# Two-layer graph network: the node rows are turned one chunk sooner, through two tables in DRAM

## The diff under test

The DRAM table becomes two, used in turn. `turn_h` is split into `store_turned` and `load_hT`. In list n, `prepare` and `add_agg` take chunk n + 3 in place of n + 2, `turn_squares` takes n + 2 in place of n + 1, and the norms are picked for n + 4. `store(n)` issues the fetch of chunk n + 3 first, right after the output's store, and the store of turned chunk n + 4 last. On VectorE `finish` moves behind the second `hT_low`, so that `out_ready` also says that `hT_f` is free. List 0 does chunk 2 in addition.

```diff
--- before.py
+++ after.py
@@ -51,7 +51,7 @@
     x1_table = nc.dram_tensor("x1_table", (N + DUMP_ROWS, D), F32, kind="Internal").ap()
     agg_table = nc.dram_tensor("agg_table", (N + DUMP_ROWS, D), F32, kind="Internal").ap()
 
-    hT_table = nc.dram_tensor("hT_table", (D, CHUNK), F32, kind="Internal").ap()
+    hT_table = nc.dram_tensor("hT_table", (2, D, CHUNK), F32, kind="Internal").ap()
 
     def full_chunks(table):
         return table[0:FULL_CHUNKS * CHUNK, :].rearrange("(c p j) d -> c p (j d)", p=P, j=ROWS)
@@ -379,6 +379,10 @@
 
             return following(*following(n, s, k))
 
+        def third_next(n, s, k):
+
+            return following(*after_next(n, s, k))
+
         def quarters(i):
 
             pair = ps_a[:, 2 * (i % 2):2 * (i % 2) + 2, :].rearrange("p t (v x) -> p (t v) x", v=2)
@@ -524,47 +528,60 @@
                 for rows, parts, bands in band_rows(x1_table, n):
                     sp.dma_start(x1_out[s % 2][parts, bands, :], rows).then_inc(x1_out_loaded[s % 2], 16)
 
-            def turn_h(n):
+            def store_turned(n, s):
 
                 columns = width(n) // BANDS
                 sp.wait_ge(turned_ready, n + 1)
-                by_band = hT_table.rearrange("(c e) t -> e c t", e=SQUARE)
+                by_band = hT_table[s % 2].rearrange("(c e) t -> e c t", e=SQUARE)
                 for a in range(BANDS):
                     rows = h_turned[a * SQUARE:(a + 1) * SQUARE, :].rearrange("e (c t) -> e c t", c=CB)
                     sp.dma_start(by_band[:, :, a * columns:(a + 1) * columns], rows[:, :, 0:columns]).then_inc(hT_stored, 16)
+
+            def load_hT(n, s):
+
                 sp.wait_ge(hT_stored, 16 * BANDS * n + 16 * BANDS)
                 sp.dma_start(hT_f[:, 0:KB * width(n)].rearrange("p (k t) -> p k t", k=KB),
-                             hT_table[:, 0:width(n)].rearrange("(k p) t -> p k t", p=P)).then_inc(hT_loaded, 16)
+                             hT_table[s % 2, :, 0:width(n)].rearrange("(k p) t -> p k t", p=P)).then_inc(hT_loaded, 16)
 
             def store(n, s, k):
 
                 sp.wait_ge(out_ready, n + 1)
                 for rows, parts, bands in band_rows(out, n):
                     sp.dma_start(rows, out_sb[s % 2][parts, bands, :]).then_inc(out_stored[s % 2], 16)
+                if has(n, 3):
+                    load_hT(n + 3, s + 3)
                 if has(n, 2):
                     load_x1_out(n + 2, s)
-                if has(n, 5):
-                    sp.wait_ge(h_ready, n + 4)
-                    load_main(n + 5, s + 5)
-                if has(n, 3):
-                    turn_h(n + 3)
+                if has(n, 6):
+                    sp.wait_ge(h_ready, n + 5)
+                    load_main(n + 6, s + 6)
+                if has(n, 4):
+                    store_turned(n + 4, s)
                 sp.wait_ge(out_stored[s % 2], 16 * ROWS * turn_of(s, k) + moved_rows(n))
                 sp.sem_inc(out_retired, 1)
 
             load_main(0, 0)
             load_main(1, 1)
-            turn_h(0)
+            store_turned(0, 0)
+            load_hT(0, 0)
             load_x1_out(0, 0)
             load_x1_out(1, 1)
             for n in (2, 3):
                 sp.wait_ge(h_ready, n - 1)
                 load_main(n, n)
-            turn_h(1)
+            store_turned(1, 1)
+            sp.wait_ge(hT_lo_ready, 2)
+            load_hT(1, 1)
             sp.wait_ge(h_ready, 3)
             load_main(4, 4)
-            turn_h(2)
+            store_turned(2, 2)
+            sp.wait_ge(hT_lo_ready, 4)
+            load_hT(2, 2)
+            sp.wait_ge(h_ready, 4)
+            load_main(5, 5)
+            store_turned(3, 3)
             store(0, 0, 0)
-            STORE_PASSES = (CHUNKS - 1 - 5 - 1) // LOADS
+            STORE_PASSES = (CHUNKS - 1 - 6 - 1) // LOADS
             with sp.Fori(0, STORE_PASSES) as i:
                 for u in range(1, LOADS + 1):
                     store(LOADS * i + u, u % LOADS, i + u // LOADS)
@@ -666,8 +683,8 @@
             def main(n, s, k):
                 if has(n, 1):
                     mix_h(n + 1, after=n)
-                if has(n, 3):
-                    pick_norm(n + 3, (s + 1) % 2)
+                if has(n, 4):
+                    pick_norm(n + 4, s % 2)
 
             def pick_norm(c, s):
 
@@ -691,6 +708,8 @@
             pool.wait_ge(ln_ready, 1)
             pick_norm(2, 0)
             mix_h(0)
+            pool.wait_ge(ln_ready, 2)
+            pick_norm(3, 1)
             main_schedule(pool, main)
 
 
@@ -887,11 +906,14 @@
                 if not first:
                     relu_hidden(n - 1, 6)
                 take_p1_p5(n, 0)
+                if first:
+                    prepare(*after_next(n, s, k), 0)
+                    prepare(*after_next(n, s, k), 1)
                 if not first:
                     hidden_high(n - 1, 6)
                     relu_hidden(n - 1, 7)
-                if has(n, 2):
-                    prepare(*after_next(n, s, k), 0)
+                if not first and has(n, 3):
+                    prepare(*third_next(n, s, k), 0)
                 if not first:
                     hidden_high(n - 1, 7)
                 take_p1_p5(n, 1)
@@ -910,8 +932,10 @@
                 relu_hidden(n, 4)
                 if has(n, 1):
                     take_mixed(n + 1, s + 1)
-                if has(n, 2):
-                    prepare(*after_next(n, s, k), 1)
+                if first:
+                    prepare(*third_next(n, s, k), 0)
+                if has(n, 3):
+                    prepare(*third_next(n, s, k), 1)
                 hidden_high(n, 4)
                 relu_hidden(n, 5)
                 hidden_high(n, 5)
@@ -1331,14 +1355,17 @@
             def main(n, s, k):
 
                 first = is_first(n)
-                if has(n, 1):
-                    turn_squares(n + 1)
+                if not first and has(n, 2):
+                    turn_squares(n + 2)
                 add_p5_to_u2(n, 0)
                 if not first:
                     hidden_low(n - 1, 6)
                 add_p5_to_u3(n, 0)
                 if not first:
                     hidden_low(n - 1, 7)
+                if first:
+                    add_agg(*after_next(n, s, k))
+                    turn_squares(n + 2)
                 add_p5_to_u2(n, 1)
                 hidden_low(n, 0)
                 add_p5_to_u3(n, 1)
@@ -1354,16 +1381,17 @@
                 if has(n, 1):
                     hT_low(n + 1, s + 1, False)
                 add_p5_to_u2(n, 3)
+                if has(n, 1):
+                    hT_low(n + 1, s + 1, True)
                 if not first:
                     finish(*preceding(n, s, k))
-                if has(n, 1):
-                    hT_low(n + 1, s + 1, True)
                 hidden_low(n, 4)
                 add_p5_to_u3(n, 3)
-                if has(n, 2):
-                    add_agg(*after_next(n, s, k))
+                if has(n, 3):
+                    add_agg(*third_next(n, s, k))
                 hidden_low(n, 5)
             add_agg(1, 1, 0)
+            turn_squares(1)
             main_schedule(dve, main, loop=lambda passes, body: looped(passes, 2 * LOADS, body))
             end = CHUNKS - 1, (CHUNKS - 1) % LOADS, (CHUNKS - 1) // LOADS
             hidden_low(CHUNKS - 1, MB - 2)
```

## The program it belongs to

```python
h = jnp.maximum(_layernorm(x, axis=-1), 0.0)
x = x + _L0_gnn_ref(h, L0_gnn_W, src, dst, edge_weight)   # first layer, 25000 edges
h = jnp.maximum(_layernorm(x, axis=-1), 0.0)
x = x + _L1_gnn_ref(h, edge_index, W1, b1, gamma, beta, W2, b2)

def _L1_gnn_ref(x, edge_index, W1, b1, gamma, beta, W2, b2):
    src, dst = (edge_index[0], edge_index[1])
    agg = jax.ops.segment_sum(x[src], dst, num_segments=x.shape[0])
    h = agg + x
    h1 = h @ W1 + b1
    mean = jnp.mean(h1, axis=0)
    var = jnp.mean(jnp.square(h1 - mean), axis=0)
    h1 = (h1 - mean) * jax.lax.rsqrt(var + BN_EPS) * gamma + beta
    h1 = jax.nn.relu(h1)
    return jax.nn.relu(h1 @ W2 + b2)
```

## Baseline

| | before |
|---|---|
| time, median of three | 3850.86 us |
| the profiled execution, time and span | 3851.82 us, 3850.0 us |
| TensorE matmul busy | 3359.1 us, 87% |
| VectorE busy | 2733.5 us, 71% |
| ScalarE busy | 2367.5 us, 61% |
| GpSimd busy | 1650.6 us, 43% |
| TensorE matmul busy, 2000 to 2400 us | 390.69 of 400 us |
| ScalarE busy in the same stretch | 300.41 of 400 us |
| granted TensorE clock in it | 1.00 |

### Profiler output for the unedited kernel

How to read it: one execution, slowest core, us unless ns; L and a number is a source line. 1 busy time by engine, 2 the same in 40 slices (tenths; PEclk the granted TensorE clock), 3 DMA queues, 4 the chain that set the end, 5 groups by cost and what they waited for, 6 DMA issues and landing times.

```text
span 3850.0 us, 70798 instructions
## 1 busy us (share of the span) xinstructions
PE 3359.1 (87%) x20654; PEld 3014.3 (78%) x20654; DVE 2733.5 (71%) x5839; ACT 2367.5 (61%) x4317; POOL 1650.6 (43%) x1483
## 2 busy tenths in 40 slices
PE   0378887578777779999999999999999999999999
PEld 0367887467666667778998898899998998999888
DVE  0356665476655569967877878778787787787786
ACT  0255555223222369967777777777777777777776
POOL 6667777688888744412222222222222222222220
PEclk9888889788888889989999999999999999999999
DMA  9988887577777789954454554554545545445443
GB/s 338 333 209 192 191 192 139 137 159 166 159 159 153 162 297 376 379 161 137 140 149 136 146 146 135 150 143 138 150 136 145 149 133 150 142 138 151 136 139 81
DMA packets 404374, 671.15 MB, mean 174 GB/s; under 512 B 46037, under 2 KB 297840, under 8 KB 398368
## 3 DMA queue, kind: packets, MB, share of 16 engines
q1 hardware_dynamic: 327952, 566.70, 46.9%
q0 software_dynamic: 75264, 102.81, 15.6%
q10 hardware_dynamic: 1072, 0.76, 0.1%
HBM read 464.03 MB, written 257.28 MB: 187 GB/s over the span
## 4 chain that ended last, share of the span: by engine, by line
PE 25%; POOL 25%; DMA 21%; issue 13%; DVE 7%; SPq 4%; ACT 4%; DVEq 0%; POOLq 0%; ACTq 0%
PE ps_a L1513 10%; DMA hT_table<-h_rows 8%; POOL x_table L614 7%; POOL agg_table L614 7%; PE ps_b L1551 6%; DMA late<-hT_table 5%; DMA x_table<-in_x 4%; POOL edge_tiles L604 4%; PE ps_b L1552 3%; SPq L534 3%; PE ps_a L1473 3%; PE ps_a L1475 2%; DMA x_table<-edge_tiles,scatter_now 2%; POOL late L664 2%; POOL late L662 2%
## 5 line engine op out<-in xcount | busy, mean ns | idle before, releaser
L1551 PE MATMUL ps_b<-w_hl,late_r 128*128 128x512 f32 x3136 | 1167.2, 398 | 0.0
L1513 PE MATMUL ps_a<-late_r,w_hi 128*128 128x256 f32 x5488 | 1055.1, 285 | 48.7 <-ACT hid_rows L867 36.8
L1513 PEld LDWEIGHTS ps_a<-late_r,w_hi 128*128 128x128 f32 x5488 | 848.8, 190 | 135.7 <-ACT hid_rows L867 53.3
L1552 PE MATMUL ps_b<-w_hl,late_r 128*128 128x256 f32 x3136 | 881.0, 281 | 0.0
L659 POOL TENSOR_TENSOR late<-late 128x256 f32<-128x256 f32 x98 | 77.0, 786 | 1647.3 <-DMA late<-hT_table 1542.1
L1513 PE MATMUL ps_a<-late_r,w_lo 128*128 128x256 f32 x2744 | 777.3, 283 | 0.0
L867 ACT ACTIVATE hid_rows<-ps_a,bn_bias,bn_scale 128x512 f32<-128x512 f32 (+1 forms) x784 | 608.1, 776 | 82.0 <-PE ps_a L1513 54.8
L1551 PEld LDWEIGHTS ps_b<-w_hl,late_r 128*128 128x128 f32 x3136 | 591.0, 188 | 80.8
L1302 DVE SCALAR_TENSOR_TENSOR late_r<-hid_rows,late_r 128x512 fp32r<-128x512 f32 (+1 forms) x784 | 587.9, 757 | 50.6 <-ACT late_r L876 40.8
L1552 PEld LDWEIGHTS ps_b<-w_hl,late_r 128*128 128x128 f32 x3136 | 592.9, 189 | 0.0
L1513 PEld LDWEIGHTS ps_a<-late_r,w_lo 128*128 128x128 f32 x2744 | 523.0, 191 | 0.0
(11 more groups left out here) (143 smaller groups left out, 5882.6 us busy)
## 6 DMA issues: line engine op xcount, KB each, us to landing
x_rows<-x_table SPq DMA_DIRECT2D x291, 512.0 KB, 4.4
late<-agg_table SPq DMA_DIRECT2D x194, 512.0 KB, 5.4
x_table<-in_x SPq DMA_DIRECT2D x10, 5000.0 KB, 33.2
agg_table<-zeros SPq DMA_DIRECT2D x40, 1250.0 KB
hT_table<-h_rows SPq DMA_DIRECT2D x388, 128.0 KB, 4.7
late<-hT_table SPq DMA_DIRECT2D x97, 512.0 KB, 3.6
x_rows<-x_table SPq DMA_DIRECT2D x388, 128.0 KB, 2.9
out<-zeros SPq DMA_DIRECT2D x388, 128.0 KB, 2.2
```

The costliest lines, as they stand in the source:

```text
L1513: ins = pe.matmul(quarters(i)[:, to, 0:half], w_part[:, weight, i, :], h_part[s % 2][:, cols], start=(first and t == 0), stop=(t == len(te ...
L1551: pe.matmul(ps_b[0:p, a, :], hid_hi[m % 4][:, at:at + p], w2, start=(m == 0), stop=(m == MB - 1), skip_group_check=True)
L1552: ins = pe.matmul(ps_b[0:p, a, 0:D], hid_lo[m % 4][:, at:at + p], w2[:, 0:D], start=False, stop=(m == MB - 1), skip_group_check=True)
```

## Expected

The prediction took TensorE to set the node chunks' pace, with gaps from ScalarE's in-order waits. It summed 3850.9 - 56 (steady gain) + 5 (first chunk) = 3800 us, 8 in 10 between 3765 and 3846 us.

## Timing with the edit

Change in run time: -1.6%.

The kernel after takes 3791.29 us, the median of four runs (3788.86 to 3794.74), beside 3852.14 us of the kernel before (3843.67 to 3863.89). The ratio is 0.9839, with a 95% interval of 0.9822 to 0.9856: 61 us, or 1.6%, faster. The profiled executions have spans of 3850.0 and 3790.5 us.

A forecast was written before the change was run, and what follows sets the result against it.

The forecast's parts named there:

- ScalarE's in-order waits open TensorE's gaps: Node chunks: ScalarE waits for fetch (67.7 us) and mixing (117.0 us); TensorE's loads lose 46.1 us behind its ReLU.
- TensorE sets the pace of the chunks: 98 node chunks from about 1680 us: TensorE sets their pace, with mixings 22.44 us apart in two consecutive chunks.
- a ring of buffers: Rival for an unchanged time: the gap only moves to another wait of the same ring; within 0.5% had 0.19.
- mixing would start 3.5 us sooner: POOL's mixing in a node chunk starts near 2615.8 instead of 2619.28 us, waiting only for its other conditions.
- the fetch go out over half a chunk ahead: Each node chunk's fetch is issued once the buffer's last reader is done, over half a chunk before rows are wanted.
- The steady gain: From 1680 us to the end: 46.1 us lost in 1800 us is 2.6%, or 56 us saved over 2,170 us.
- The first chunk was to cost 5 us more: Start of the node chunks: one more chunk of ReLUs, sum and turn comes first, estimated at 5 us lost.
- POOL's mixing slowing VectorE's reads of the down products by 0.3 us a chunk: Rival in node chunks: net slowing of 0.3 us a chunk, 29 us, ends about 3875 us; slower by over 0.5% had 0.09.

## Review

### Why the prediction was right, and where it was off

**The main cause.** Before, the node stage was bound for some two thirds of the time (an estimate from the chain of waits) by a ring that TensorE isn't part of: fetch of the turned rows, mixing, ScalarE's copies and ReLUs, sum, turn, store, next fetch. One turn of it took 22.44 us in a traced chunk, for 21.33 us of matmuls. The pace was 22.0 us on average, with matmuls for 25.9% of the chain of waits between 2000 and 3500 us. The change fetches rows that were stored a chunk ago, so the store (5.49 us in the ring) isn't waited for. The ring opens, the chunk falls to 21.33 us, and the kernel from 3852.14 to 3791.29 us. Two kernels show it that keep the rest of the change, with `finish`, VectorE's last step for the output rows, in its old place. With the fetch early the kernel took 3792.26 us; with the fetch again behind the store of the next rows it took 3861.50 us, beside 3856.25 us of before: the whole gain was gone.

**That ScalarE's in-order waits open TensorE's gaps** was right as the last link. Between 2000 and 3800 us ScalarE waited 67.7 us for the fetch and 117.0 us for the mixing before the change, and not at all after. When mixing alone was held back, by one more hidden block, with the fetch early, ScalarE waited 3.14 us in the traced chunk, TensorE's weight loads 1.73 us behind it, and the kernel took 3980.47 us.

**That TensorE sets the pace of the chunks** was wrong for most of the chunks of the kernel before. The prediction took ScalarE's waits for a delay within each chunk, and named a ring of buffers only as a way in which nothing would change. It had no reason why a chunk takes 22.0 us rather than something else. The chain of waits of before, which comes back from one fetch to the next without a matmul, has that in it.

**That mixing would start 3.5 us sooner, bound by its other conditions,** was right. It starts 1.04 us behind the start of the low half of block 1, where 0.9 us was forecast and 4.40 us was traced before, and the release is a half of the down products. The forecast had the fetch go out over half a chunk ahead of that; it is issued 10.4 us ahead (2604.42 and 2614.81 us), a little under half of 21.33 us, which is ample for a fetch of 4.3 us.

**The steady gain was put at 56 us; it was some 65.** From the first product to the end the node stage took 3850.0 - 1679.96 = 2170.0 us before and 3790.5 - 1684.20 = 2106.3 us after, 64 us less, with some 1 us lost at its start (see below). The term was sized from one wait of the weight loads, the one for the hidden ReLU (46.1 us in 1800). The weight loads also waited 12.9 us for ScalarE's copy of the fifth product in that window, and the change removed this too. Both together scale to 59.0 / 1800 x 2170 = 71 us, somewhat more than came. That the scaled wait came so near is in part luck, as a wait of the weight loads isn't the length by which the ring exceeds TensorE's work: 22.0 - 21.33 us over 97 chunks is 65 us.

**The first chunk was to cost 5 us more; it cost some 1 us.** The first 80 us from the first product, in the kernel before (TensorE's matmul time and count stand first behind the length):

```profile
1679.96:1759.96 80.00, 77.77 (x513) 72.08 (x514) 56.22 (x90) 57.28 (x105) 11.85 (x18) 0.93 0.44 132
```

and in the kernel after:

```profile
1684.20:1764.20 80.00, 76.86 (x505) 70.97 (x506) 56.24 (x91) 59.63 (x111) 12.07 (x22) 0.93 0.50 152
```

Eight matmuls fewer at 21.33 / 148 = 0.144 us each are 1.2 us. What offsets the gain more is that the products begin 4.2 us later. Of this 3.8 us is there already in the stage before: GpSimd's last instruction of the Gram stage, whose code is the same, starts at 1651.53 us instead of 1647.70. In six other kernels that keep most of the change, the products start at 1682.8 to 1687.2 us, all later than before. These are single traces, and why the earlier stages differ is open. The start of 4.2 us and the 1.2 us together stood in for the 5 us of the forecast by luck, so that its 3800 us was 9 us too high, nearly all of it the steady term.

**The way to a slower kernel, POOL's mixing slowing VectorE's reads of the down products by 0.3 us a chunk,** did not occur. These reads took a mean of 686 to 687 ns before and after, though mixing moved onto them. Mixing itself got faster: its third subtraction took 1.19 us before and 0.73 us after. Where the slowing does exist, on the low halves, it costs the kernel after nothing: with four subtractions that nobody waits for added to POOL beside them the pair took 2.07 us instead of 1.28, and the kernel 3793.74 us, at a ratio to before of 0.983, as without them. Before the change the four subtractions of the mixing were slowed too, to 4.4 us from 3.0, and lay in the ring; what share of its length that was worth, no run shows.

**The rest of the change.** Issuing the fetch behind the stores of the next rows, without waiting for them, gave 3811.04 us, at a ratio to before of 0.9868: the larger part of the gain, but TensorE's weight loads still waited for ScalarE's ReLU in some chunks (12.7 us between 2000 and 3700 us). `finish` back in its old place, with a semaphore wait of the queue in its stead, gave 3792.26 us: no share. It isn't harmless, however. With the fetch behind a store, `finish` in its new place cost 175 us against before (4035.47 us), and with it in its old place nothing.

### What to carry to other kernels

- Follow the chain of waits over one period of a steady loop. If it comes back to where it began without the busiest engine, the loop is bound by a ring there, and the ring's length sets the pace; look at several periods, as the two can take turns. A link taken out of it, here a store and its landing, pays until the busiest engine closes up (21.33 us here), and nothing beyond.
- When a step moves within an in-order list, ask what idle time it used to fill and what it starts on another queue. Here `finish` filled VectorE's wait, and it starts ten DMA issues that stand ahead of the store.
- Slower instructions are not yet lost time: look for who waits for them, or add the cost where nobody waits and time it.

### What the runs showed of the hardware

- Issuing takes time. The queue took 1.85 us to issue four DMAs of 128 KB and about 5.0 us for the ten that stand ahead of the store (2615.99 to 2621.03 us). With `finish` in its new place and the fetch behind the store, this made the store of the turned rows 1.4 us late, with the rows ready.
- A fetch of 512 KB took 3.5 to 3.6 us (median) with the queue empty behind a landed store, 4.3 us in the kernel after, and 5.9 us when issued right behind four stores.
- Every kernel here that fetches behind a store of the same rows waits for its semaphore; in the trace of before the fetch is issued at 2637.62 us, 5.5 us after the last store's issue. The Trainium skill, page "DMA: Bandwidth & Descriptors", section "Two DMAs through the same engine are not ordered", says that a read behind a write in the same queue may see old data, and that the completion semaphore is the ordering there is. By that page the wait can't be dropped by trusting the order of one queue; no run here tried it.
- POOL's subtractions slowed VectorE's instructions with two inputs in SBUF (the pair of low halves, 1.28 to 2.07 us) but not its reads of the down products, with an input in PSUM (686 to 687 ns in the mean, in the kernel after with the subtractions beside them and in the kernel before without). They were slowed in turn (0.74 us each in the kernel after, 1.18 to 1.34 us for three of the four in the traced chunks of before). The Trainium skill, page "SBUF — State Buffer", section "SBUF: two separate sides", says that VectorE with two SBUF inputs and a GpSimd instruction that reads SBUF contend for one pair of ports. The trace agrees on which instructions are touched.
